# Image 1's attention: the weighted sum stands four query tiles behind its scores, not five

**Trace summary.** How to read it: one execution, slowest core, us unless ns; L and a number is a source line. 1 busy time by engine, 2 the same in 40 slices (tenths; PEclk the granted TensorE clock), 3 DMA queues, 4 the chain that set the end, 5 groups by cost and what they waited for, 6 DMA issues and landing times. The chain is left out here.

```text
span 2825.1 us, 46617 instructions
## 1 busy us (share of the span) xinstructions
PE 2601.6 (92%) x14668; PEld 1393.1 (49%) x14668; DVE 2397.6 (85%) x4580; ACT 2096.6 (74%) x3973; POOL 2317.3 (82%) x1804
## 2 busy tenths in 40 slices
PE   4787777779999999999999999799999999999999
PEld 2222222345555555555555555455555555555554
DVE  7999999978989999999999998578877777777766
ACT  7454554459999999999999999566666666666656
POOL 2798999949999999999999999567777777777757
PEclk8899999989999999999999999899999999999999
DMA  4666666435555555555555554499999999999970
GB/s 150 176 174 180 158 158 164 126 96 135 132 127 135 132 126 135 133 129 132 135 134 132 127 135 102 83 167 174 184 189 188 188 188 185 189 186 188 188 139 34
DMA packets 745656, 419.13 MB, mean 148 GB/s; under 512 B 690113, under 2 KB 701377, under 8 KB 744258
## 3 DMA queue, kind: packets, MB, share of 16 engines
q1 hardware_dynamic: 745410, 416.15, 68.6%
HBM read 239.12 MB, written 5.90 MB: 87 GB/s over the span
## 5 line engine op out<-in xcount | busy, mean ns | idle before, releaser
L1407 POOL TENSOR_TENSOR p_lo<-p,p_hi 128x768 f16<-128x768 f32 x432 | 711.5, 1647 | 95.6 <-ACT p L1224 95.3
L1723 ACT ACTIVATE p_rows<-s_ps,max_neg,escale 128x1024 f32<-128x1024 f32 (+2 forms) x432 | 429.6, 994 | 310.0 <-DVE max_neg L1745 310.0
L1905 POOL TENSOR_TENSOR u<-p_rows,xt 128x1024 f16<-128x1024 f32 (+2 forms) x288 | 465.2, 1644 | 143.4 <-DVE xt L1770 142.7
L1223 ACT ACTIVATE p_hi<-s_ps,escale 128x384 f16<-128x384 f32 x864 | 513.6, 594 | 64.0 <-PE s_ps L1005 52.4
L1735 DVE TENSOR_REDUCE max_parts<-s_ps 128x1 f32<-128x512 f32 (+1 forms) x720 | 431.1, 634 | 142.3 <-PE s_ps L1606 138.3
L1295 DVE TENSOR_REDUCE max_parts<-max_ps 128x1 f32<-128x384 f32 x864 | 468.3, 547 | 95.0 <-PE max_ps L1019 77.6
L1224 ACT ACTIVATE p<-s_ps,escale 128x384 f32<-128x384 f32 x864 | 513.4, 594 | 0.0
L1389 POOL TENSOR_TENSOR ch<-h,xt 128x384 f32<-128x384 f32 x384 | 384.8, 1002 | 2.8 <-issue 2.7
L711 POOL TENSOR_TENSOR ch<-h,c_sb 128x512 f32<-128x512 f32 (+1 forms) x320 | 362.8, 1166 | 5.6 <-DMA dx_rows<-rows_dram 3.2
L1250 DVE TENSOR_TENSOR_SCAN h<-da,state,dbx 128x384 f32<-128x384 f32 x320 | 321.2, 1004 | 5.8 <-ACT da L1132 3.8
L1905 POOL TENSOR_TENSOR ur<-p_rows,xt 128x1024 f16<-128x1024 f32 x144 | 232.6, 1644 | 92.2 <-DVE xt L1770 92.2
(11 more groups left out here) (297 smaller groups left out, 5360.5 us busy)
## 6 DMA issues: line engine op xcount, KB each, us to landing
rows<-rows_dram SPq DMA_DIRECT2D x384, 384.0 KB, 5.1
dx_rows<-rows_dram SPq DMA_DIRECT2D x256, 256.0 KB, 4.2
dx_rows<-rows_dram SPq DMA_DIRECT2D x64, 128.0 KB, 2.9
pick<-in_pick SPq DMA_DIRECT2D x4, 1024.0 KB
xin<-in_xin SPq DMA_DIRECT2D x2, 1152.0 KB, 6.5
xres<-in_xin SPq DMA_DIRECT2D x2, 1152.0 KB, 7.8
pT_hi<-xt SPq DMA_TRANSPOSE x144, 4.7
out<-out_sb SPq DMA_DIRECT2D x8, 256.0 KB, 2.0
```

The source lines that it names most:

```text
L1223: nc.scalar.activation(p_hi[:, n % PR, j, :], src, ACT.Exp, scale=sc).then_inc(exp_hi, 1)
L1407: nc.gpsimd.tensor_tensor(p_lo[:, n % PR], p32[:, n % PR], p_hi[:, n % PR], ALU.subtract).then_inc(lo_in, 1)
L1723: nc.scalar.activation(to_32, src, ACT.Exp, scale=head(T), bias=mneg[:, n % 2:n % 2 + 1]).then_inc(exp_in, 1)
L1905: nc.gpsimd.tensor_tensor(p_lo[n % PH][:, lo:hi], p32[:, k % PX, 0:hi - lo], p_hi[:, n % PH, lo:hi], ALU.subtract).then_inc(lo_in, 1)
```

**Old kernel.**

| what | value |
|---|---|
| median of 3 runs | 2830.93 us (2827.32 to 2835.28) |
| the profiled execution's own time | 2826.87 us |
| its span | 2825.1 us |
| busy TensorE / DVE / POOL / ACT | 2601.6 / 2397.6 / 2317.3 / 2096.6 us |
| mean granted TensorE clock | 0.981 |
| image 1's attention, from the trace | about 1990 to 2740 us |
| transposes (pT_hi, pT_lo), issue to landing, median | 4.7 us |

**Computes.**

```python
qkv = x @ w_qkv
q, k, v = jnp.split(qkv, 3, axis=-1)
q, k, v = (to_heads(q), to_heads(k), to_heads(v))
scores = jnp.einsum('bhid,bhjd->bhij', q, k) * d ** (-0.5)
A = jax.nn.softmax(scores, axis=-1)
z = jnp.einsum('bhij,bhjd->bhid', A, v)
return z.transpose(0, 2, 1, 3).reshape(B, N, h * d) @ w_out + b_out
```

**Change tried.** The constant goes from 5 to 4. The places that read it are TensorE's weighted_sum and DVE's loop, where it sets the step of the copy of z:

```diff
-BEHIND = 5
+BEHIND = 4
```

**Outcome.** Slower: a run takes 13.7% more time than it did.

The changed kernel takes 3217.16 us (median of 4 runs, 3210.98 to 3221.61), the kernel before 2829.12 us beside it. The ratio is 1.1365, with a 95% interval from 1.1346 to 1.1383: 388 us slower. The instructions are the same 46617; only the order of TensorE's sums and of DVE's copies of z differs.

What follows compares the result with a forecast made beforehand. TensorE was taken to bound image 1's attention, paying every stop in full. 2831 us plus 301 of standing and 77 of lost clock made 3209, taken as 3200 us, range 3115 to 3245.

Steps and rivals of the forecast that it cites:

- TensorE sets the pace, so idle time is paid in full: In image 1's attention TensorE is busy 18.84 of a row's 18.88 us, so any stop there is paid in full.
- The transpose cannot come sooner: A row's last transpose follows maximum, exponentials, cast and subtraction of a tile whose scores keep their place, on engines without backlog.
- Before, the sum had a few tenths of a microsecond of slack, and the new wait is 6.4 us: Transpose lands about 2129.8; the sum began at 2130.09, now 2123.38, so TensorE stands 6.4 us, 301 us over 47 rows.
- A landing of 4.8 us: Time a row's last pT_lo transpose, issued at 2124.99, was taken to need to land, at about 2129.8.
- The clock falls after the standing, for 1.6 us a row: After each row's stand TensorE loses clock, 0.41 x 4 = 1.6 us, 77 us over 47 rows.
- The stand-in for it, the end of the attention: At this attention's end, after some 3 us idle, the granted clock was 0.59 for 4 us; assumed for each stand.
- The loop's tail gains under 3 us: At the end of the loop, asking for the sum earlier saves under 3 us.
- The sum: Whole kernel: 2831 us plus 301 of standing and 77 of clock loss gives 3209 us, taken as 3200.

**Why the prediction was right.**

Main cause: TensorE, which sets the pace of this stage, stands still in 47 of the 48 rows until the last transposed tile of the row has landed, 6.7 us in the row read, and then runs at half clock for some 3.8 us. With the sum reading operands that need no transpose, and all else as changed, the kernel took 2811.88 us, not 3217.16; the kernel before took 2829.12.

- *TensorE sets the pace, so idle time is paid in full.* Right. A row of three query tiles grew from 18.88 to 27.21 us, with the other engines' busy time unchanged; 47 x 8.33 = 391 us, and 388 were measured.
- *The transpose cannot come sooner.* Right. From the end of the last tile's scores to the issue of its last transpose it is 8.59 us in both kernels.
- *Before, the sum had a few tenths of a microsecond of slack, and the new wait is 6.4 us.* This step failed in the first half. In the row read there was no slack: the first product followed the issue of the transpose by 5.10 us before, by 5.06 after, and by 5.00 and 5.07 in the two runs that filled the wait with discarded products or put scores ahead of it. A landing of 4.8 us, taken from the profile, is not the time until the waiting product starts. So the kernel before was already waiting, about 0.2 us in a row such as the one read, and the changed kernel with sums that wait for no transpose beat it by 0.7%. The new standing time is 6.68 us, of which 0.2 were paid before: 6.48 a row, near the 6.4 said, because two small errors partly cancel; that closeness is luck.
- *The clock falls after the standing, for 1.6 us a row.* The mechanism was right, the size a little low: 12 products in 3.80 us instead of 1.95, that is 1.85 us a row, 87 us in all. The stand-in for it, the end of the attention, was one case, and there TensorE was idle in two pieces, of 0.74 and 2.48 us. That it is the idle time and not the DMA traffic which does this, the changed kernel with 28 discarded products in each wait shows: 3123.36 us, 94 us less, with more work, the clock at 1.00 behind the wait and the DMA share still at 1.07. The Trainium skill ("TensorE: Matmul & The Clock Gate", Part 1, "What's actually happening") tells of two levels of the clock gate, half and full. The slow stretch at 0.50 agrees.
- *The loop's tail gains under 3 us.* It gained nothing. From the start of the last score product to that of the last product of the sums it is 16.8 us before (2723.1 to 2739.9) and 17.2 after (3105.1 to 3122.3), 2.8 us of them now spent waiting for transposes.
- *The sum.* Said: 301 us of standing and 77 of clock, and 3200 us. By the measured row it is 47 x (6.48 + 1.85) = 391 us. By the pages of the two profiles TensorE's idle time ahead of the sums grew by 302 us (9.7 to 311.9) and its busy time, with the same instructions, by 88 (2601.6 to 2689.3). 3217 us were measured, inside the range.

**What to carry to other kernels.**

The distance between a producer's step and its consumer's step is a count of tiles, but what has to fit into it is a latency: here 8.6 us from the end of a tile's scores to the issue of its last transpose and 5.1 from there to the first product, against the 7.0 us that TensorE took from those scores to the sum's new place. Read where the consumer would stand on the timeline and when its last input comes; where the engine that sets the pace arrives first, the difference is paid at every repetition, and its lost clock with it. A wait that the profile hardly shows may still be there: compare the distance from issue to use, not the landing time, before calling something slack.

**What was not expected of the hardware.**

- From the issue of a transpose to the first product that waits for it there were 5.00 to 5.10 us in one row of each of four kernels (the median of their 47 rows is 5.0 to 5.1), against a median landing of 4.8 us and a record of the issue of only 2.4 us in the row of the changed kernel. The Trainium skill ("Perfetto Trace Analysis", "DMA Instruction — HWDGE (DVE, Sync)") says that the span shown for such an instruction leaves out the movement of the data; the 2.38 us record beside 5.06 us agrees.
- With the first part of each sum put behind the step's scores, the one pause of 6.5 us became three, in one row of 1.82, 0.29 and 1.78 us with 2.6 us of work among them. Behind such pauses 25 sums of 47 ran at full pace, and 22 had products at the slow one. So cutting a pause into pieces saved the clock in about half of the rows, not in all.
- Work whose result is thrown away, put into a wait that remains, made the changed kernel 94 us faster: TensorE kept its clock at 1.00, where it was 0.50 without that work.
